# A two-layer attention and mixture-of-experts kernel: wider key copies, maxima in place, half-precision one-hots, unrolled experts, output bias on GpSimd

## The diff under test

`prepare`: the keys are copied four columns at a time, from four banks of PSUM, in four copies of 1232 elements on each of ScalarE and VectorE; the order of the small steps changes, and ScalarE takes over the copies of `woT` and `v1`. `attend_first`: the reduction writes the maxima straight into the queries in half precision, with no low part, and the factor 1/64 moves into the block mask. `route`: the one-hots, their indices and the token numbers are half precision with the token innermost, and one product of token number and one-hot replaces two. `experts`: TensorE's loop is unrolled, the expert of the next tile is read in the middle of a step, and the last quarter of the first product comes ahead of the second. `attend`: the maxima are written by one operation with no low part, and the bias is added to the rows by GpSimd.

```diff
@@ -82,7 +83,7 @@
     put("blocks", p[:, None] // HD == np.arange(P // HD)[None, :])
     w = p % HR
     put("rows", np.stack([w < 2 * HD, (w >= 2 * HD) & (w < 3 * HD),
-                          MSCALE * ((w == 3 * HD) | (w == 3 * HD + 1))], 1))
+                          MSCALE * (w == 3 * HD)], 1))
...
-    put("part", p[:, None])
+    put("share", (w[:, None] // HD == np.arange(4)[None, :]) / MSCALE)
     ci = np.arange(4)
-    put("mrows", MSCALE * (p[:, None] % 32 // 2 == 8 * (ci[None, :] % 2) + ci[None, :] // 2))
+    put("mrows", MSCALE * (p[:, None] % 32 == 16 * (ci[None, :] % 2) + 2 * (ci[None, :] // 2)))
...
-    put("tileid", np.broadcast_to(np.arange(NT), (P, NT)))
+    put("tokenid", p[:, None] + P * (np.arange(2 * NT)[None, :] // 2) - HALF_S)
...
-        bank = [L.bank(f"prep_ps{i}") for i in range(8)]
+        bank = ctx.enter_context(nc.psum_tensor("prep_ps", [P, 8, 512], F32))
...
+        rest = [("wpT", 0), ("wpT", 1), ("wpr", 0), ("wpr", 1), ("woT", 0), ("woT", 1)]
         rest += [("v1", b) for b in range(B)]
-        for i in range(HEADS):
-            steps += [("khi", i), ("kcat", i)] + rest[i:i + 1]
+        for i in range(4):
+            steps += [("khi", i), ("kcat", i)] + [rest[0:4], rest[4:8], [], rest[8:]][i]
         index = {s: n for n, s in enumerate(steps)}
-        on_act = {("khi", i) for i in range(HEADS)} | {("v0", b) for b in range(B)}
+        on_act = {s for s in steps if s[0] in ("khi", "v0", "woT", "v1")}
         acts = [s for s in steps if s in on_act]
         dves = [s for s in steps if s not in on_act]
+        WIDE = 4
+        first_bank, users, held = {}, {}, {}
+        at = 0
+        for s in steps:
+            own = [(at + j) % 8 for j in range(WIDE if s[0] in ("khi", "kcat") else 1)]
+            assert own[0] % len(own) == 0, s
+            first_bank[s], users[s] = own[0], [held[j] for j in own if j in held]
+            held.update({j: s for j in own})
+            at += len(own)
+        wide_keys = lambda at: bank[:, at:at + WIDE, 0:B * KEYS].rearrange("p c (b k) -> p b k c", b=B)
+
         with nc.Block() as block:
...
-                nc.gpsimd.tensor_tensor(G["blocks4"][:, :], blocks[:, 0:4], blocks[:, 4:8], ALU.add)
+                nc.gpsimd.tensor_copy(G["blocks4"][:, :], G["const"][:, CC["share"][0]:CC["share"][1]])
...
                 for n, (what, i) in enumerate(steps):
-                    if n >= 8:
-
-                        old = steps[n - 8]
-                        if old in on_act:
-                            pe.wait_ge(s_act, acts.index(old) + 1)
-                        else:
-                            pe.wait_ge(s_dve, dves.index(old) + 1)
-                    ps = bank[n % 8]
+                    after(pe, s_act, max([acts.index(old) + 1 for old in users[what, i] if old in on_act], default=0))
+                    after(pe, s_dve, max([dves.index(old) + 1 for old in users[what, i] if old not in on_act], default=0))
+                    ps = bank[:, first_bank[what, i], :]
...
-                        last = mm(ps[:, 0:B * KEYS], copies[:, i % 8, :, :].rearrange("p r e -> p (r e)"), k0[:, 0, i // 8, :],
-                                  start=True, stop=True)
+                        for j in range(WIDE):
+                            col = WIDE * i + j
+                            last = mm(bank[:, first_bank[what, i] + j, 0:B * KEYS],
+                                      copies[:, col % 8, :, :].rearrange("p r e -> p (r e)"), k0[:, 0, col // 8, :],
+                                      start=True, stop=True)
                     elif what == "kcat":
-                        mm(ps[:, 0:B * KEYS], upper[:, i % 8, :], k0[:, 0, i // 8, :], start=True, stop=False)
-                        last = mm(ps[:, 0:B * KEYS], lower[:, i % 8, :], k0[:, 1, i // 8, :], start=False, stop=True)
+                        for j in range(WIDE):
+                            col = WIDE * i + j
+                            out = bank[:, first_bank[what, i] + j, 0:B * KEYS]
+                            mm(out, upper[:, col % 8, :], k0[:, 0, col // 8, :], start=True, stop=False)
+                            last = mm(out, lower[:, col % 8, :], k0[:, 1, col // 8, :], start=False, stop=True)
...
                 for m, (what, i) in enumerate(acts):
                     act.wait_ge(s_pe, index[(what, i)] + 1)
-                    ps = bank[index[(what, i)] % 8]
+                    ps = bank[:, first_bank[what, i], :]
                     if what == "v0":
-                        nc.scalar.activation(v0[:, i, :], ps[0:KEYS, 0:D], ACT.Copy).then_inc(s_act, 1)
+                        last = nc.scalar.activation(v0[:, i, :], ps[0:KEYS, 0:D], ACT.Copy)
+                    elif what == "woT":
+                        last = nc.scalar.activation(G["woT"][:, i, :], ps[:, 0:D], ACT.Copy)
+                    elif what == "v1":
+                        last = nc.scalar.activation(G["v1"][:, i, :, 0:HD],
+                                                    ps[0:KEYS, 0:D].rearrange("p (h e) -> p h e", h=HEADS), ACT.Copy)
                     else:
-                        dst = G["khi"][0].rearrange("p b (k c) -> p b k c", c=HEADS)[:, :, :, i]
-                        nc.scalar.activation(dst, ps[:, 0:B * KEYS].rearrange("p (b k) -> p b k", b=B), ACT.Copy) \
-                            .then_inc(s_act, 1)
+                        dst = G["khi"][0].rearrange("p b (k c) -> p b k c", c=HEADS)[:, :, :, flat(i, WIDE)]
+                        last = nc.scalar.activation(dst, wide_keys(first_bank[what, i]), ACT.Copy)
+                    last.then_inc(s_act, 1)
...
                                                        blocks[:, :, None].broadcast_to([P, 8, HD]), ALU.mult)
                     elif what == "kcat":
-                        dst = G["kcat"][0].rearrange("p b (k c) -> p b k c", c=HEADS)[:, :, :, i]
-                        last = nc.vector.tensor_scalar(dst, ps[:, 0:B * KEYS].rearrange("p (b k) -> p b k", b=B), rows[:, 2:3],
-                                                       None, ALU.add)
...
                     last.then_inc(pr_done, 1)
...
-                def maxima(f):
-                    act.wait_ge(max_ok, 2 * f + 2)
-                    after(act, qT_done, f - 3)
-                    nc.scalar.activation(qcat[:, f % 4, :, 3 * HD], nmax[:, f % 2, :], ACT.Copy, scale=1 / MSCALE).then_inc(m_ch, 1)
...
                 def maximum(f, c):
+
                     dve.wait_ge(s_done, 2 * f + c + 1)
-                    nc.vector.tensor_reduce(nmax[:, f % 2, flat(c, 8)].rearrange("p (g j) -> p g j", g=2),
+                    after(dve, qT_done, f - 3)
+                    nc.vector.tensor_reduce(qcat[:, f % 4, flat(c, 8), 3 * HD].rearrange("p (g j) -> p g j", g=2),
                                             s_ps[:, :, 0:CH].rearrange("p g (j k) -> p g j k", j=4),
                                             AX.X, ALU.max, negate=True).then_inc(max_ok, 1)
-
-                def maxima(f):
-                    q3 = qcat[:, f % 4, :, :]
-                    dve.wait_ge(m_ch, f + 1)
-                    nc.vector.scalar_tensor_tensor(q3[:, :, 3 * HD + 1], nmax[:, f % 2, :], 1 / MSCALE, q3[:, :, 3 * HD],
-                                                   ALU.mult, ALU.subtract).then_inc(m_ok, 1)
...
+        hi_f, lo_f = L.sb("hi_f_r", [P, NT, 2], F16), L.sb("lo_f_r", [P, NT, 2], F16)
         cmp_, cnt = L.sb("cmp_r", [1, ET, E]), L.sb("cnt_r", [1, ET])
-        rowhot = L.sb("rowhot_r", [P, 2, Q, 2, P], F16)
-        halfhot = L.sb("halfhot_r", [P, 2, Q, 2, HALFT], F16)
-        tokhot = L.sb("tokhot_r", [P, 2, Q, 2, 2, HALFT], F16)
+        rowid, halfid = L.sb("rowid_r", [P, P, 2 * Q], F16), L.sb("halfid_r", [P, HALFT, 2 * Q], F16)
+        tokenid = L.sb("tokenid_r", [P, 2 * NT], F16)
+        rowhot = L.sb("rowhot_r", [P, 2, P, 2 * Q], F16)
+        halfhot = L.sb("halfhot_r", [P, 2, HALFT, 2 * Q], F16)
+        tokhot = L.sb("tokhot_r", [P, 2, HALFT, 2 * Q], F16)
         tab = L.sb("tab_r", [P, HALFT])
         w = L.sb("w_r", [P, 2, HID])
         w_in = [L.sem(f"w_in{i}_r") for i in range(2)]
...
-                weights(0)
-                weights(1)
-                for q in range(NT // Q):
-                    if q + 2 < CHUNKS:
-                        weights(q + 2)
-                    act.wait_ge(s_hot, 2 * q + 2)
-
-                    after(act, s_tab, q - 1)
-                    nc.scalar.activation(tokhot[:, q % 2, :, :, 1, :], halfhot[:, q % 2, :, :, :], ACT.Copy,
-                                         scale=col("part")).then_inc(s_place, 1)
+                nc.scalar.activation(tokenid[:, :], col("tokenid"), ACT.Copy).then_inc(s_ids, 1)
+                nc.scalar.activation(rowid[:, :, :], col("rowid")[:, :, None].broadcast_to([P, P, 2 * Q]), ACT.Copy) \
+                    .then_inc(s_ids, 1)
+                nc.scalar.activation(halfid[:, :, :], col("halfid")[:, :, None].broadcast_to([P, HALFT, 2 * Q]), ACT.Copy) \
```

(130 more changed lines are left out.)

25 lines of the change are left out of this document (2 added, 23 removed).

## The program it belongs to

```python
# x: (4, 1024, 256), ctx: (4, 77, 256)
# 1. attention with Wq, Wk, Wv, Wp; causal mask (query index >= key index)
Q = (ln(x) @ Wq).reshape(b, 16, sq, 16); K = (ctx @ Wk).reshape(b, 16, 77, 16); V likewise
x = x + (softmax(where(causal, Q @ K^T, -inf)) @ V).swapaxes(1, 2).reshape(b, sq, 256) @ Wp
# 2. mixture of 8 experts, two for each token
probs = softmax(ln(x) @ router_w.T); topv, topi = top_k(probs, 2); topv = topv / (sum(topv) + 1e-9)
h = gelu(ln(x) @ w1[e]); y = h @ w2[e]           # w1: 256 x 1024, w2: 1024 x 256 for each expert e
x = x + sum over the two experts of topv * y
# 3. attention without a mask; one 16 x 16 matrix for each of q, k, v, shared by all heads
x = x + softmax(q @ k^T / 16) @ v @ Wo.T + bo    # bo: 256 biases
# 4. low-rank feed-forward
x = x + gelu(ln(x) @ U1 @ V1 + b1) @ U2 @ V2 + b2
```

## Where the time went without the edit

| | value |
|---|---|
| median of 3 executions | 1176.7 us |
| lowest and highest | 1174.6 and 1181.83 us |
| the profiled execution's own time | 1178.49 us |
| its span in the trace | 1176.7 us |
| mean granted TensorE clock | 0.905 |
| PE busy | 977.4 us (83%) |
| VectorE busy | 688.2 us (58%) |
| ScalarE busy | 525.2 us (45%) |
| GpSimd busy | 403.6 us (34%) |

### Profiler output for the unedited kernel

One profiled execution on the slowest core, in us unless ns is written; L12 is line 12 of the kernel. 1 busy time (PEld: TensorE's weight loads), 2 busy tenths in 40 slices (PEclk: granted clock), 3 DMA queues, 4 the chain that ended last, 5 costly groups with the idle time before them and its releaser, 6 DMA issues. The chain is left out here.

```text
span 1176.7 us, 25405 instructions
## 1 busy us (share of the span) xinstructions
PE 977.4 (83%) x8252; PEld 659.6 (56%) x8253; DVE 688.2 (58%) x1618; ACT 525.2 (45%) x882; POOL 403.6 (34%) x535
## 2 busy tenths in 40 slices
PE   5588999997502899999999999999368888886996
PEld 3344555554302688888888888888223444343552
DVE  5845777775689344444444444444598888624652
ACT  3646777776314233333333333333035555543663
POOL 2165666762100333332221222211554443003441
PEclk9657999998755899999999999999669999997999
DMA  6132234323433111111111111111532221000112
GB/s 173 40 78 65 71 107 116 110 90 93 136 99 105 37 53 39 50 50 39 53 40 49 53 36 53 43 46 45 137 93 74 63 64 50 2 1 1 39 52 56
DMA packets 77349, 76.59 MB, mean 65 GB/s; under 512 B 25389, under 2 KB 70304, under 8 KB 77280
## 3 DMA queue, kind: packets, MB, share of 16 engines
q1 hardware_dynamic: 70464, 57.08, 16.8%
q0 software_dynamic: 6816, 18.62, 6.1%
HBM read 52.41 MB, written 23.25 MB: 64 GB/s over the span
## 5 line engine op out<-in xcount | busy, mean ns | idle before, releaser
L1295 DVE CAST hh_e<-h_e 128x512 f16<-128x512 f32 x156 | 66.3, 425 | 239.4 <-ACT h_e L1273 149.3
L1227 PE MATMUL up_ps<-xT_e,experts 128*128 128x256 f16 x624 | 171.4, 275 | 8.1 <-issue 6.6
L1228 PE MATMUL up_ps<-xT_e,experts 128*128 128x256 f16 x624 | 171.1, 274 | 0.0
L1229 PE MATMUL up_ps<-xT_e,experts 128*128 128x256 f16 x624 | 171.1, 274 | 0.0
L1241 PE MATMUL y_ps<-experts,hh_e 128*128 x624 | 170.1, 273 | 0.1
L1273 ACT ACTIVATE h_e<-up_ps 128x512 f32<-128x512 f32 x156 | 93.1, 597 | 172.6 <-PE up_ps L1229 172.6
L1242 PE MATMUL y_ps<-experts,hh_e 128*128 x624 | 170.1, 273 | 0.0
L1243 PE MATMUL y_ps<-experts,hh_e 128*128 x624 | 170.1, 273 | 0.0
L1168 POOL COPY idx_e<-token 128x2 int32 (+1 forms) x39 | 25.5, 653 | 320.9 <-PE xT_ps_e L1212 263.9
L1297 DVE TENSOR_TENSOR hh_e<-h_e,hh_e 128x512 f16<-128x512 f32 x156 | 108.1, 693 | 5.4
L1171 POOL DMA_INDIRECT x_e<-xh_scratch,idx_e x78 | 75.8, 972 | 41.9 <-POOL idx_e L1168 30.0
(11 more groups left out here) (268 smaller groups left out, 2028.5 us busy)
## 6 DMA issues: line engine op xcount, KB each, us to landing
experts<-in_L_ffn_w SPq DMA_DIRECT2D x22, 512.0 KB, 4.1
y_scratch<-y_e SPq DMA_DIRECT2D x39, 256.0 KB, 3.0
w_r<-in_L_ffn_w SPq DMA_DIRECT2D x10, 512.0 KB, 3.9
x<-in_x SPq DMA_DIRECT2D x32, 128.0 KB, 4.5
experts<-in_x SPq DMA_DIRECT2D x64, 64.0 KB, 2.5
x_scratch<-experts SPq DMA_DIRECT2D x16, 256.0 KB, 2.5
xh_scratch<-experts SPq DMA_DIRECT2D x16, 256.0 KB, 2.8
x_a<-x_scratch SPq DMA_DIRECT2D x32, 128.0 KB
```

The lines of the kernel that those rows point to most:

```text
L1227: mm(out, w[0], xT[0][:, c, :], start=c == 0, stop=False)
L1228: mm(out, w[0], xT[1][:, c, :], start=False, stop=False)
L1229: last = mm(out, w[1], xT[0][:, c, :], start=False, stop=c == DC - 1)
L1295: nc.vector.tensor_copy(hh[0][:, q % 2, :], h[:, q % 2, :]).then_inc(hhi_ok, 1)
```

## Timing with the edit

New time over old: 0.953, so faster.

The change made the kernel faster: a median of 1122.84 us (1119.52 to 1124.58) against 1179.26 us before over the same comparison, a ratio of 0.953 with a 95% interval of 0.950 to 0.957. The profiled execution took 1119.52 us, its span is 1117.7 us, and the mean granted clock is 0.923 against 0.905. That is 56 us less where 30 were forecast, and just under the low end of the forecast range, 1125.

What follows compares the result with a forecast made beforehand. The prediction took nearly the whole span as one chain of stages, each paced by some engine, and summed savings by stage: 12 + 5 + 5 + 3 + 5 = 30 us, giving 1147 us, range 1125 to 1163.

Steps and rivals of the forecast that it cites:

- its five terms: Savings by stage: preparation 12 us, routing 5, experts 5, first attention 3, second attention 5; together 30 us.
- Preparation, forecast 12 us: Key copies of four adjacent columns, 1.6 to 2 us per 1232 elements; VectorE's 23.2 us become about 7.
- Routing, forecast 5 us: VectorE is the chain in routing; half precision gains between nothing and at most 6 us, taken as 5.
- the weights' loads then hold a round near 3.1 us: In routing, weight loads with two buffers limit a round to near 3.1 of 3.8 us, an estimate.
- Experts, forecast 5 us: PE-bound experts lose 0.18 us a turn, 6.6 us in all; straight code with early expert read recovers 5.
- Second attention, forecast 5 us: Dropping 32 bias matmuls of about 0.11 us each and half the maxima's handling saves 5 us.
- First attention, forecast 3 us: Second write of the maxima and its 5.3 us wait disappear, but PE is busy over nine tenths: 3 us.
- an earlier clock: A shorter preparation may also keep PE's clock up earlier; no size given.
- The strongest way to lose: Four-bank PSUM reads cost as much as scattered writes, straight code starves PE, GpSimd's additions delay gathers: 1195 us.

## Afterwards

### Why the prediction was wrong: three of its five terms were too small

**The outcome.** The time fell by 56 us where 30 were forecast. Preparation gave 11.5 us, the first attention 15.9, routing 7.1, the experts 12.9 and the second attention 12.4. The direction was right, and the terms for preparation and, nearly, routing were right in size. The sum failed in the other three, which were forecast at 13 us together and gave 41.2. The largest miss is the first attention, and its main cause is that TensorE waited for the maxima while the pipeline filled: with the maxima written in place and nothing else changed, this filling took 63.4 us instead of 73.9.

**Preparation, forecast 12 us, measured 11.5.** The forecast read from the copies of 308 elements (1563 ns on VectorE and 1712 ns on ScalarE with every sixteenth element written, 713 ns written contiguously) that the cost lay in scattered two-byte writes, and put a copy with runs of four at 1.6 to 2 us. It measured 1501 ns and 1197 ns for 1232 elements, a little below that. With the wide copies, the new order of the small steps and ScalarE's two extra kinds of copies, and nothing outside preparation changed, it ended at 36.7 us, against 47.8. These three were not tried apart; VectorE's key copies fell from 23.2 to 6.0 us.

**Routing, forecast 5 us, measured 7.1.** The one-hot of 1024 elements went from 1219 ns to 685 when all of its operands were half precision. This one and the two smaller ones of a round became 0.53, 0.32 and 0.33 us shorter, which makes up the step of a round from 3.83 us to 2.65. No kernel with routing alone changed was run. The forecast that the weights' loads then hold a round near 3.1 us held for the later six rounds, where the weight conversion waits for ScalarE and ScalarE for loaded weights: 3.1 us on average. The first two rounds took 2.65 us, ahead of that limit, so the bound that was drawn from it, at most 6 us for the stage, was too low. By the Trainium skill (VectorE: DVE Perf Modes, What auto-detection actually checks) a two-source operation with all tensors 16-bit and step one takes two elements a cycle. The rows agree in direction: about 0.67 ns an element against 1.19, start of the operation included.

**Experts, forecast 5 us, measured 12.9: the failed step is the size of the loop's turn.** The forecast took the idle time that the profile gives before the first product, 0.18 us a turn and 6.6 us in all. Matmul records overlap: they are 0.27 us long and start 0.11 us apart. At the turn the starts are 0.45 us apart, so each turn lost 0.45 - 0.11 = 0.34 us. With the loop unrolled and nothing else changed the stage fell from 452.6 to 439.7 us, the whole of it, so reading the next tile's expert early and the new order of the quarters added nothing measurable. The straight code did not starve TensorE: its starts stay 0.11 us apart. The Trainium skill (Runtime: NRT & Kernel Launch, Instruction fetch mechanics) says that a taken branch whose target lies outside the pages already fetched must wait for a fetch, and that this is one reason why kernels prefer full unrolling. The direction agrees with the 12.9 us; whether a fetch makes up the 0.34 us no run here shows.

**Second attention, forecast 5 us, measured 12.4: the failed step is that the bias matmul was priced by its columns.** At 0.11 us for each of 32 tiles it would cost 3.5 us. But it stood last in the projection, in a ring in which VectorE adds the result and TensorE waits for that addition before it transposes the next rows into the same bank. VectorE's addition began 0.25 us after the projection's own matmuls with it and 0.04 us without. With only the bias moved to GpSimd, the commonest gap from one addition to the next was 5.51 us, where kernels that keep the bias matmul have 5.72, and the stage fell from 233.2 to 223.2 us. The shift of 0.21 us over 32 tiles is 6.7 us of these 10.0; the rest is within what the stage differs by from one profile to another (230.5 to 237.8 us with the same code). GpSimd's 32 additions of 717 ns delayed nothing that the gap shows: it is 5.51 us after the whole change too. The maxima's single write in this stage was not run alone; the 2.4 us that remain for it are no more than the same code varies by.

**First attention, forecast 3 us, measured 15.9: the failed step is that TensorE was taken to be busy over nine tenths all through the stage.** It was busy 93% of the time from 120 to 282 us, and the part of the stage from the first projection on did give about 3 us. But in the first 74 us, ahead of the first projection, it was busy 81%, at a granted clock of 0.63, and this part fell by 12.5 us. There the maxima, a few numbers for each row, were written late in the step: the high part stood in ScalarE's order behind an exponential and a copy of the next tile's work, the low part on VectorE waited for it, and TensorE's transposes of the queries waited for both, 6.3 us in all. With the maxima written in place and nothing else changed these waits are gone, and this part took 63.4 us, against 71.4 to 75.5 us in the four kernels that keep the old code there. The whole stage fell from 279.2 to 266.6 us; that kernel's median fell by 5.8 us, less than its stage.

The forecast mentioned an earlier clock, but gave it no price, and the cause that it named, a shorter preparation, is not borne out: with preparation alone changed the first attention took 277.8 us, and the clock over its first part was 0.67, within the 0.61 to 0.68 of the kernels with the old code. Without the waits it was 0.70 to 0.79. The Trainium skill (TensorE: Matmul & The Clock Gate, Loop structure matters more than you think) says that the loop structure decides whether matmuls stay back to back, with the clock up, or wait long in between and lose it. The kernels without these waits agree. A kernel with longer waits, 10.6 us, does not: it was granted 0.70 as well, and took 72.3 us where the one without waits took 63.4 at the same clock. So the waits themselves can account for most of the cost, and whether they also held the clock down is not shown.

**What in the maxima's detour cost it** was narrowed down by keeping all of its work. With both parts written by VectorE in the old place, the stage took 281.1 us. With the same two writes right behind the reduction that feeds them, one step earlier, it took 266.8, of which 58.0 ahead of the first projection, with no wait. So the main cause in this stage is the late place of the writes in the step, behind other work in an engine's order. The change moved them to the earliest place by making the reduction itself the write. In the old place the two writes were also long, 0.74 and 1.03 us on average over the first seven tiles against 0.22 and 0.24 us in the early place. How much of the gain is the shorter queue and how much the shorter writes was not separated.

**The strongest way to lose did not occur in any part.** Reading four banks of PSUM cost 1.22 ns an element on VectorE (1501 ns for 1232), the straight code had no gaps, and GpSimd's additions stayed off the path.

### What to carry to other kernels

Price a gap between pipelined matmuls by the distance of their starts less the usual pitch (here 0.45 - 0.11 us), not by the idle column, and price a matmul that ends a ring by how much later its consumer starts (here 0.25 - 0.04 us), not by its columns. Judge a change by the part of a stage in which it acts: a pipeline that is bound by TensorE once it is full can be bound by waits while it fills. Before taking a small operation out, look where it stands in its engine's order; here moving it right behind its input took 12 us off the stage with all of the work kept.

### What the runs showed of the hardware that was not expected

- Half-precision writes with a stride of 32 bytes cost 4.4 ns an element on both engines (four of VectorE's copies back to back took 5.44 us, so 1.36 us for 308 elements). In runs of four the cost was 1.22 ns on VectorE and 0.97 ns on ScalarE, with the source spread over four banks.
- Two VectorE operations on 16 elements a partition took 0.70 and 1.16 us while GpSimd ran two half-precision products of 616 elements (75.07 to 77.46 us), and 0.21 and 0.26 us where they were placed earlier and GpSimd was in operations on one element. That GpSimd is in such products does not suffice for it: in the kernel before, the low part took 0.24 us at 68.40 us, while GpSimd was in two of them (67.34 to 69.73 us). Why the operations stretch was not tried.
- The turn of TensorE's loop cost 0.34 us with 96 matmuls in the step. The load of a register from the expert table, 0.30 us, cost nothing where the code was straight.
